# Normalising attention features in place and moving them by DMA instead of transposing them

**Profile.** One profiled execution on the slowest core, in us unless ns is written; L12 is line 12 of the kernel. 1 busy time (PEld: TensorE's weight loads), 2 busy tenths in 40 slices (PEclk: granted clock), 3 DMA queues, 4 the chain that ended last, 5 costly groups with the idle time before them and its releaser, 6 DMA issues.

```text
span 2608.1 us, 51150 instructions
## 1 busy us (share of the span) xinstructions
PE 2454.3 (94%) x16660; PEld 1207.0 (46%) x16660; DVE 2041.9 (78%) x6823; ACT 1855.4 (71%) x4292; POOL 983.9 (38%) x1810
## 2 busy tenths in 40 slices
PE   4499999999999999999999999999999999999994
PEld 3244444444444445444444444444444444443333
DVE  2477788788888888888888888888888888888753
ACT  3177777777777777777777777777777777777672
POOL 1122244443334434334443433444343344424243
PEclk8899999999999999999999999999999999999996
DMA  2656545645664664566466456546646654655301
GB/s 87 132 108 107 119 90 118 131 81 126 112 123 92 121 131 78 128 114 121 92 123 131 76 129 114 117 92 127 129 74 133 108 122 92 120 99 74 77 16 61
DMA packets 258137, 275.33 MB, mean 106 GB/s; under 512 B 87248, under 2 KB 187856, under 8 KB 257872
## 3 DMA queue, kind: packets, MB, share of 16 engines
q1 hardware_dynamic: 257872, 272.06, 53.4%
HBM read 169.74 MB, written 100.66 MB: 104 GB/s over the span
## 4 chain that ended last, share of the span: by engine, by line
PE 66%; DVE 14%; ACT 7%; POOL 5%; issue 3%; DMA 2%; SPq 0%; ACTq 0%; DVEq 0%; POOLq 0%
PE a_pv L848 16%; PE a_s L829 16%; PE a_bank L861 13%; PE a_bank L886 6%; DVE a_masked L1025 5%; PE a_bank L906 4%; PE a_bank L891 4%; ACT a_probs L946 3%; PE a_bank L924 3%; DVE p_left L1063 2%; DVE a_row_part L1030 2%; POOL f_xq L1189 2%; PE a_bank L877 2%; POOL f_scaled L1185 2%; PE a_bank L870 1%
## 5 line engine op out<-in xcount | busy, mean ns | idle before, releaser
L946 ACT ACTIVATE a_probs<-a_s 128x512 f32<-128x512 f32 (+3 forms) x3072 | 1404.7, 494 | 446.1 <-PE a_s L829 422.8
L1025 DVE CUSTOM_DVE_ANT_0 a_masked<-a_bank,w_causal 128x128 f32<-128x128 f32 (+3 forms) x2048 | 901.4, 485 | 159.5 <-PE a_bank L861 156.9
L829 PE MATMUL a_s<-a_q,a_k 99*128 99x512 bf16 (+3 forms) x3072 | 992.9, 331 | 21.7 <-ACT a_probs L946 19.1
L861 PE MATMUL a_bank<-a_k,a_q 96*128 96x512 bf16 (+3 forms) x3072 | 790.1, 327 | 33.8 <-DMA a_q<-scratch_qk 22.6
L1030 DVE TENSOR_REDUCE a_row_part<-a_bank 128x1 f32<-128x512 f32 x1024 | 667.8, 683 | 131.3 <-PE a_bank L861 127.0
L1133 POOL TENSOR_SCALAR_AFFINE_SELECT a_probs<-a_probs 128x512 f32<-128x512 f32 x512 | 325.1, 635 | 898.1 <-ACT a_probs L946 898.1
L848 PE MATMUL a_pv<-a_probs,a_v 128*32 128x512 f32 (+3 forms) x6144 | 656.7, 499 | 5.2 <-POOL a_probs L1133 5.2
L829 PEld LDWEIGHTS a_s<-a_q,a_k 99*128 99x128 bf16 x3072 | 289.5, 97 | 645.6 <-ACT a_probs L946 476.3
L861 PEld LDWEIGHTS a_bank<-a_k,a_q 96*128 96x128 bf16 x3072 | 289.4, 98 | 228.2 <-issue 25.2
L886 PE MATMUL a_bank<-p_xt,w_qk 128*128 128x256 f32 x1024 | 274.7, 393 | 30.9 <-DVE p_left L1063 20.0
L1161 POOL TENSOR_TENSOR p_parts<-p_left,p_parts 128x256 bf16<-128x256 f32 x256 | 174.5, 683 | 307.7 <-ACT p_parts L963 307.6
(11 more groups left out here) (92 smaller groups left out, 1877.6 us busy)
## 6 DMA issues: line engine op xcount, KB each, us to landing
scratch_qk<-p_parts SPq DMA_DIRECT2D x96, 512.0 KB, 5.9
a_k<-scratch_qk SPq DMA_DIRECT2D x384, 128.0 KB, 6.7
a_q<-scratch_qk SPq DMA_DIRECT2D x384, 128.0 KB, 7.2
p_xt<-batch_transposed SPq DMA_DIRECT2D x32, 512.0 KB, 5.1
scratch_v<-p_v SPq DMA_DIRECT2D x32, 512.0 KB, 3.4
a_vin<-scratch_v SPq DMA_DIRECT2D x64, 256.0 KB, 9.6
scratch_out<-a_out_n SPq DMA_DIRECT2D x128, 128.0 KB, 2.6
f_x<-L_attn_batch SPq DMA_DIRECT2D x32, 512.0 KB, 4.1
```

What stands on the lines that cost most here:

```text
L829: nc.tensor.matmul(s_ps[(HG * s + h) % S_BANKS][:, 0:cols], k_stack[buf][0:STACK, h, kt * P:(kt + 1) * P], q_stack[buf][0:STACK, h, first: ...
L861: last = nc.tensor.matmul(into[:, i * n:(i + 1) * n], q_stack[buf][0:ROWS, h0 + i, qt * P:(qt + 1) * P], k_stack[buf][0:ROWS, h0 + i, k0:k ...
L946: nc.scalar.activation(probs[s % PROBS][:, h, 0:cols], s_ps[(HG * s + h) % S_BANKS][:, 0:cols], ACT.Exp, scale=SCALE).then_inc(exp_done, 1)
L1025: last = nc.vector.tensor_tensor_reduce(out=masked[job.bank][:, i * cols:(i + 1) * cols], in0=from_bank[:, i * cols:(i + 1) * cols], in1=W ...
```

**Timings so far.**

| | before |
|---|---|
| median of three runs | 2618.22 us |
| the profiled execution's own time | 2609.78 us |
| its span | 2608.1 us |
| TensorE matmuls busy | 2454.3 us (94%) |
| VectorE busy | 2041.9 us (78%) |
| ScalarE busy | 1855.4 us (71%) |
| GpSimd busy | 983.9 us (38%) |
| mean granted clock | 0.978 |
| DMA packets, moved | 258137, 275.33 MB |

**Task.**

```python
qkv = sn_dense(x, W_qkv, u_qkv, sigma_qkv)        # weights divided by their spectral norm
att = einsum("bhqd,bhkd->bhqk", q, k) * 16 ** -0.5  # causal mask, then softmax
o = einsum("bhqk,bhkd->bhqd", softmax(masked(att)), v)
x = layernorm(x + sn_dense(o, W_proj, u_proj, sigma_proj))
x_q = clip(x / input_scale, -448, 448).astype(float8_e4m3fn).astype(float32) * input_scale
x = layernorm(x + x_q @ (weight_fp8 * weight_scale).T + bias)
```

**Modification.**

- `values` still leaves features by queries, but nothing turns them around. The sums of exponentials move by DMA to a tile of 128x16 (`sum_move`), VectorE inverts them (`inverse`), they go to DRAM (`inv_store`) and come back repeated over 32 rows a head (`inv_load`), GpSimd multiplies the evacuated features in place (`normalise`), and four DMAs put the heads straight into `f_ot` (`o_move`), of which there are now two, one per batch in turn. These hops are laid two steps apart.
- `out`, `f_ot`, the scratch tensor for the output and its load are gone.
- The twelve loads of a group's stacks become six: the weights' columns are reordered so that a row of a stack is contiguous in DRAM, and parts used several times are loaded with a repeated source. The shift rows take three DMAs in place of four.
- Maxima, shifts and side pieces take all four banks in turn.
- The side pieces are in another order, the norm chains are more spread out, the store of the queries and keys comes two slots later, and the last chain of a batch is carried into the next batch's script.

```diff
-                            W["qk"][:, c, :, part * GD:(part + 1) * GD],
-                            qkv_raw[:, c, part * D:(part + 1) * D].rearrange("p (g d) -> p g d", g=NG),
+                            W["qk"][:, c, :, part * GD:(part + 1) * GD].rearrange("p g (d h) -> p g d h", h=HG),
+                            qkv_raw[:, c, part * D:(part + 1) * D].rearrange("p (g h d) -> p g d h", g=NG, h=HG),
...
-X_BANK = (0,)
-M_BANK = (1, 2, 3)
+X_BANK = (0, 1, 2, 3)
+M_BANK = (0, 1, 2, 3)
 ALL_BANKS = (0, 1, 2, 3)
 COLS = 256
 BETWEEN = 0.95
+
+
+NORMALISE = {9: [("sum_move", 0, 1)], 0: [("inverse", -1, 1)],
+             1: [("sum_move", -1, 0), ("inv_store", -1, 1)], 2: [("inv_load", -1, 1)],
+             3: [("inverse", -1, 0)], 4: [("normalise", -1, 1), ("inv_store", -1, 0)], 6: [("o_move", -1, 1), ("inv_load", -1, 0)],
+             8: [("normalise", -1, 0)], 10: [("o_move", -1, 0)]}
...
-    out.insert(MAXIMA_LATE + 3, Event("out", 0, 1, 0, 0.9, M_BANK))
     out.insert(14, Event("shift", 0, 0, 0, 0.3, M_BANK))
-    out.insert(8, Event("out", -1, 0, 0, 0.9, M_BANK))
...
-            pick = 0
-            while (pick < len(todo) and todo[pick].kind == "out" and steps_spent <= steps_cost
-                   and len(out) < evacuated_at.get((todo[pick].u, todo[pick].x), 10 ** 6) + 4):
-                pick += 1
-            if pick == len(todo):
-                break
-            e = todo.pop(pick)
+            e = todo.pop(0)
...
+        out += [Event(kind, u + du, c) for kind, du, c in NORMALISE.get(s, ()) if not (first and du < 0)]
...
-    slots[-1].append(Event("p_store_qk", ahead, 0, h))
     for t in range(HT):
         pe = Event("p_v", ahead, t, h, 0.95, fills)
         slots.append([pe, Event("p_v_copy", ahead, t, h, needs=pe)])
+    slots[-3].append(Event("p_store_qk", ahead, 0, h))
...
-    for c in range(KC):
-        pe = Event("f_ot", ahead, c, h, 0.55, fills)
-        front.append([pe, ev("f_ot_copy", c, pe)])
-    ot_last = pe
-    front[-1].append(ev("f_load_o", 0, pe))
...
-    slots = front0 + p0[:8] + front1[:2] + back0 + front1[2:] + p0[8:] + p1[:8] + back1 + p1[8:]
-    mid0_at, mid1_at = len(front0), len(front0) + 8 + 2 + len(back0) + 4
-    after0_at = len(front0) + 8 + 2 + len(back0)
-    after1_at = mid1_at + 12 + len(back1)
-    beside(slots, (middle0, mid0_at), (after0, after0_at), (middle1, mid1_at), (after1, after1_at))
-    slots[len(slots) - 7].append(Event("f_load", f_ahead + 1, 0, 0, needs=front1[-1][0]))
-    return slots
+    slots = front0 + p0 + back0 + front1 + p1 + back1
+    mid0_at, after0_at = len(front0), len(front0 + p0 + back0)
+    mid1_at = after0_at + len(front1)
+    beside(slots, (carried, 0), (middle0, mid0_at), (after0, after0_at), (middle1, mid1_at))
+    slots[-3].append(Event("f_load", f_ahead + 1, 0, 0, needs=front1[-1][0]))
+    return slots, after1
...
-    for r in range(len(Q_PARTS)):
-        rows = slice(r * HD, (r + 1) * HD)
-        for stack, part, first in ((T["k_stack"], K_PARTS[r], GD), (T["q_stack"], Q_PARTS[r], 0)):
-            src = S["qk"][bass.ds(b, 1), g, part, first:first + GD, :]
-            eng.dma_start(stack[buf][rows, :, :], src.rearrange("a (h d) n -> (a d) h n", h=HG)
-                          ).then_inc(T["stack_loaded"][buf], 16)
+    q_stack, k_stack, loaded = T["q_stack"][buf], T["k_stack"][buf], T["stack_loaded"][buf]
+    row = 0
+    for part in range(3):
+        parts = 3 - part
+        rows = slice(row, row + parts * HD)
+        k_rows = S["qk"][b, g, 0:parts, GD:P, :].rearrange("t (d h) n -> t d (h n)", h=HG)
+        eng.dma_start(k_stack[rows, :, :], k_rows).then_inc(loaded, 16)
+        q_rows = S["qk"][b, g, part, 0:GD, :].rearrange("(d h) n -> d (h n)", h=HG)
+        eng.dma_start(q_stack[rows, :, :], q_rows.unsqueeze(0).to_broadcast([parts, HD, HG * N])
+                      ).then_inc(loaded, 16)
+        row += parts * HD
...
+    last += [Event(kind, NG + du, c) for s in range(NS) for kind, du, c in NORMALISE.get(s, ()) if du < 0]
...
+                        stack = q_stack[(NG * it + u) % STACKS]
+                        for part in range(3):
+                            sp.dma_start(stack[ROWS + part:ROWS + part + 1, :, x * HALF:(x + 1) * HALF],
+                                         shift_t[x][part:3 * HG:3, :]).then_inc(shift_loaded[x], 16)
+                    group = NG * it + u
+                    if e.kind == "sum_move":
+
+                        sp.wait_ge(evacuated, 2 * group + 1 - x + 1)
+                        wait_past(sp, inv_ready, 2 * group - x)
+                        sp.dma_start(sums[x][:], out_t[x][HD:P:2 * HD, :]).then_inc(sums_moved[x], 16)
+                    if e.kind == "inv_store":
+
+                        sp.wait_ge(inv_ready, 2 * group + 1 - x + 1)
+                        sp.dma_start(S["inv"][group, x].rearrange("(p f) -> p f", p=P), inv_sum[x][:]
+                                     ).then_inc(inv_stored[x], 16)
+                    if e.kind == "inv_load":
+
+                        sp.wait_ge(inv_stored[x], 16 * (group + 1))
+                        wait_past(sp, normalised, 2 * group - x)
+                        rows = S["inv"][group, x].rearrange("(h n) -> h n", h=HG).unsqueeze(1)
+                        sp.dma_start(inv_wide[x][:], rows.to_broadcast([HG, 2 * HD, HALF])).then_inc(inv_loaded[x], 16)
+                    if e.kind == "o_move":
+
+                        sp.wait_ge(normalised, 2 * group + 1 - x + 1)
+                        to_batch, g = group // NG, group % NG
+                        if to_batch >= 2:
+
+                            sp.wait_ge(x1_ready, HT * 2 * (to_batch - 1) + HT)
                         for head in range(HG):
-                            sp.dma_start(q_stack[(NG * it + u) % STACKS][ROWS:STACK, head, x * HALF:(x + 1) * HALF],
-                                         shift_t[x][3 * head:3 * head + 3, :]).then_inc(shift_loaded[x], 16)
-                    if e.kind == "out":
-
-                        sp.wait_ge(free[job.bank], job.after)
-                        g = u % NG
-                        dst = S["out"][bass.ds(it + u // NG, 1), x, :, :, g * GD:(g + 1) * GD]
-                        sp.dma_start(dst.rearrange("a p t n -> (a p) t n"),
-                                     out_n[x][:].rearrange("p t h d -> p t (h d)")).then_inc(out_stored[x], 16)
+                            row = g % 2 * GD + head * HD
+                            sp.dma_start(f_o_t[to_batch % 2][row:row + HD, g // 2, x * HALF:(x + 1) * HALF],
+                                         out_t[x][32 * head:32 * head + HD, :]).then_inc(o_moved[x], 16)
...
-                    if e.kind == "out":
-                        pe.wait_ge(evacuated, 2 * group + 1 - x + 1)
-                        for t in range(HT):
-                            last = nc.tensor.transpose(into[:, t * P:(t + 1) * P], out_t[x][:, t * P:(t + 1) * P],
-                                                       W["ident"][:])
-                        last.then_inc(full, 1)
-
                     if e.kind == "p_qk":
                         if x == 0:
                             pe.wait_ge(p_loaded[h], 16 * (it + u + 1))
@@ -891,19 +895,13 @@
                             last = nc.tensor.matmul(into[:, 0:D], p_x_t[h][:, c, x * P:(x + 1) * P], W["v"][:, c, :],
                                                     start=c == 0, stop=c == KC - 1)
                         last.then_inc(full, 1)
-                    if e.kind == "f_ot":
+                    if e.kind == "f_pj":
+                        b, at = it + u, (1 - h) * HALF + x * P
                         if x == 0:
-                            pe.wait_ge(o_loaded, 16 * (half_number(e, it) + 1))
-                        for t in range(HT):
-                            last = nc.tensor.transpose(into[:, t * P:(t + 1) * P], f_o[:, t, x * P:(x + 1) * P],
-                                                       W["ident"][:])
-                        last.then_inc(full, 1)
-                    if e.kind == "f_pj":
-                        if x == 0:
-
-                            pe.wait_ge(free[made.bank], made.after)
+
+                            pe.wait_ge(o_moved[1 - h], head_moves * NG * (b + 1))
...
+                            last = nc.tensor.matmul(into[:, 0:D], f_o_t[b % 2][:, c, at:at + P], W["proj"][:, c, :],
...
-                            act.wait_ge(inv_ready, 2 * group + 1 - x)
+                        wait_past(act, o_moved[x], head_moves * group)
...
-                    if e.kind == "f_ot_copy":
-                        act.wait_ge(full, made.number + 1)
-                        nc.scalar.activation(f_o_t[:, x, :], bank[made.bank][:], ACT.Copy
-                                             ).then_inc(free[made.bank], 1)
...
-                    if e.kind == "out":
-                        dve.wait_ge(full, job.number + 1)
-                        view = bank[job.bank][:].rearrange("p (t h d) -> p t h d", t=HT, h=HG)
```

(121 more changed lines are left out.)

6 lines of the change are left out of this document (removed).

**Effect.** Slower: a run takes 33.2% more time than it did.

The changed kernel takes 3487.37 us (median of four runs, 3476.91 to 3502.12) against 2619.78 us for the kernel before on the same chips: a ratio of 1.332, with an interval of 1.3264 to 1.3376. The forecast was 2518 us. The kernel is 868 us slower.

A forecast was written before the change was run, and what follows sets the result against it. TensorE was taken to bound the kernel: 2618 - 125 (transposes) + 10 (masks) + 8 (last group) = 2511, put at 2518 us with some waits on VectorE; 8 times in 10 between 2480 and 2565 us.

The forecast's parts named there:

- GpSimd's products: On GpSimd, which also makes causal masks for `values`: 128 added products, 168 us of work; blocked masks cost about 10 us.
- the tail: Behind the last group: inverse store, load, product and move before the projection, 10 to 12 us, so 8 us lost.
- waits on VectorE: Some of TensorE's time turns into waits on VectorE, already 83% busy; this moves the sum from 2511 to 2518 us.
- two steps apart, so they are hidden: Four DMAs in a row per half, two steps of about 3.4 us apart: hidden except behind the last group.
- The strongest way to slower: In-order DMA sequencer: late hop holds stack loads and evacuation, TensorE stalls 2 to 3 us per group, 2650 us; slower 0.06.
- The removed transposes: On TensorE: 512 feature transposes and 256 of loaded ones go, 118 us together as a lower bound, counted as 125 us.
- The shared banks at zero: Banks shared by maxima, shifts and side pieces: counted as zero, as was the new order of pieces.

**Why the prediction was wrong.**

**What it said.** TensorE bounds the kernel, 768 transposes go, worth 125 us; GpSimd's products cost 10 us, the tail 8; the DMA hops are hidden; with 7 us for waits on VectorE, 2518 us. Measured: 3487 us.

**The step that failed: the stack loads were counted as nothing.** The prediction priced the four hops and had no term for the six loads of the stacks that replaced twelve. They are the main cause. Four of the six have an outermost dimension of 3 or 2, and in the trace the DMA share behind them is 0.19, then 0.13 with all compute engines idle; times 16, that is 3 and 2 DMA engines. The 8 KB move of the sums behind them landed after 21.2 us, and VectorE stood 63 times, 899.9 us in all, in front of one small reciprocal. With twelve loads of 16 outermost rows and the rest of the change in place the kernel took 2725 us: 762 of the 868 us came from the shape of these loads. The kernel before with these six loads alone took 3226 us, 605 us more, though it has none of the hops.

The size fits, as an estimate from shapes and rows. Two loads of 384 KB over 3 engines and two of 256 KB over 2 put 512 KB on each of the two busiest, if the two are among the three. At 53 GB/s on 2 engines, 26.5 GB/s each, that is 524,288 / 26,500 = 19.8 us at least; in the first microseconds each engine is slower (90 GB/s at a share of 0.41 is 13.7 GB/s each). From the first load's issue at 1499.8 us to the landing of the sums at 1527.8 us it was 28 us. That the two are among the three no row shows by number; the Trainium skill says it ("DMA: Bandwidth & Descriptors", section "Why a DMA increments its semaphore by 16 and not by 1": on trn2 a DMA on the hardware path, as SyncE's here are, takes the lowest-numbered of the core's engines). The trace goes with it: 3 engines' worth is busy while loads of both kinds are outstanding (0.19, not the 0.31 of five), then 2 (0.13), then 1 (0.07).

**Hops "two steps apart, so they are hidden": wrong too.** A hop does not take its own time but that of what stands ahead of it. With full-width loads the sum move behind them still took 8.4 us in the chain of one group, against 7.1 us for two steps (2725 / 64 / 12 is 3.5 us each), after the sequencer had spent 7.4 us on issuing the loads ahead of it, and the kernel stayed 4.0% slower than before. With the stack loads left out (all but those of the first three groups) it was 2.2% faster, and the kernel before without them only 0.1% faster. So some 160 us were the price of standing behind full-width loads. That queue was there before the change: the load of V, issued right behind the stack loads, took this long to land in the trace of the kernel before:

```profile
DMA to landing us min/median/max: 7.9/9.6/16.5
```

Its median was 9.7 us in the changed kernel with full-width loads, 24.2 us with narrow ones and 3.4 us with the stack loads left out. The kernel before lost some 4 us to these loads, and the change put the sum move right behind it. Moving the full-width loads to the sixth step of a group gave 3266 us, since the rows of the shifts then landed late (TensorE waited 443 us for them). Taking the inverse two steps later gave 2884 us, with 191 us of waits for causal masks behind GpSimd's wait. The schedule has two kinds of urgent small move, the sums and the shift rows, and each place that was tried for the loads is ahead of one of them.

**The strongest way to slower: the right neighbourhood, the wrong size and route.** The forecast named a late hop that holds the in-order sequencer, 2 to 3 us a group, 2650 us, at a chance of 0.06. The hop was late by 14 us a group beyond its slot, because of the engines that the loads ran on. The sequencer was held as forecast, 760.5 us in all for the stored inverses, but the chain that ended last ran through the sum move (38% of the span), for which VectorE stood. The clock adds to it: in the hole the granted clock fell to 0.50, its mean was 0.858 over the run, and the matmuls of the query and key projection averaged 423 ns in place of 393 ns.

**The removed transposes: right in sign, too large by a factor of about two.** The changed kernel without stack loads against the kernel before without them is 2606.8 - 2554.3 = 52 us faster. TensorE's busy time differs by 2462.1 - 2382.6 = 80 us. The prediction took the 118 us of the transposes' rows as a lower bound and counted 125; it was no lower bound. That neighbouring matmuls take up some of the time that such a row claims is the likely reason, and not shown. The tail took its part: from the last evacuation's start to the projection 12.8 us in place of 4.6 us, 8 us as estimated. The profiled executions' spans differ by 2612.5 - 2554.9 = 58 us, so 58 + 8 = 66 of the 80 us are accounted for. The other 14 us are more idle time of TensorE, most of it in mid-run (314.50 us busy of 320 against 315.85 in the kernel before without loads, which comes to some 11 us over the span). No run splits it further; a cost of GpSimd's products, forecast at 10 us, can't be much more than that.

**The shared banks at zero: right.** With full-width loads the kernel took 2731 us with the banks apart and 2725 us with them shared.

**The account.** Each time taken against the kernel before timed beside it: 868 us is, rounded, 764 (narrow loads in place of full-width ones) + 160 (standing behind full-width loads) - 57 (what remains of the change). The plain differences of the times are 762, 171 and 65 us; the kernel before took 2619.8, 2621.1 and 2610.8 us on the chips in question. The split into the last two rests on a run in which groups attend over old stacks, with the same work of the engines and 96 MB less to move.

**What to carry to other kernels.**

Look at the outermost dimension of both sides of a DMA before joining several into one: here six loads, four of them with 3 or 2 outermost, were far slower than twelve of the same bytes with 16, and a DMA share of 3/16 or 2/16 while everything waits is how that looks in the trace. A hop through DMA is priced by what is queued ahead of it, so read from the trace how long the bulk loads ahead of a small urgent move take to issue and to land (here 10 to 24 us), and list every in-order engine that will stand at its semaphore. To price a suspected queue, leave the bulk loads out in both kernels: it shows at once what the rest of the change is worth.

**What the runs showed of the hardware that was not expected.**

- Issuing is held up as well. With narrow loads, an issue of the sum move took 602 ns in the median and 8638 ns at most; with full-width loads the most was 1272 ns. With the narrow loads issued two steps later, three issues of shift rows behind them took 14.87 us in one group.
- DMAs of 8 KB rows on 2 engines moved 53 GB/s and on 3 engines 76 GB/s, some 26 GB/s each, while the other 14 or 13 stood idle.
- With TensorE idle from about 1517 to 1528 us in one group, its granted clock was 0.73 over 1520 to 1524 and 0.50 over 1524 to 1528, and still 0.50 over the next 4 us of work. Total busy time of TensorE therefore rose although 768 matmuls were removed.
